# A four-layer graph network on one core: the last layer's transposes, moments and output passes rearranged

### Which function is being tuned?

```
h = jnp.maximum(_layernorm(x, axis=-1), 0.0)
msg_sum = jax.ops.segment_sum(h[src], dst, num_segments=N)
neigh_mean = msg_sum / jnp.maximum(deg, 1.0)[:, None]
h = jnp.einsum('nd,od->no', neigh_mean, Wl) + bl + jnp.einsum('nd,od->no', h, Wr)
mu = h.mean(axis=0)
var = h.var(axis=0)
h = (h - mu) * jax.lax.rsqrt(var + BN_EPS) * gamma + beta
x = x + jax.nn.relu(h)
```

### What does the change do?

In the last layer each of the five groups of the layer norm signals TensorE, which transposes it by itself, while VectorE goes on with the split. After the first range, its own mean over its 500 nodes is formed (one reduce, one small product on TensorE after the second range's sums) and kept as a shift. Each range's values less the shift are added into a small array of two blocks, their squares into another, as soon as the range is there; one reduce and one product of 192 columns at the end give both moments, and the variance is E[d^2] - E[d]^2. Mean and scale are folded into one factor and one addend per feature. GpSimd applies factor and addend to groups 3 and 4 (four passes), VectorE to groups 0 to 2, and VectorE makes the ReLU-and-add pass of all five.

```diff
@@ -59,6 +59,7 @@
 NEG_SLOPE, SOFTMAX_EPS = 0.2, 1e-16
 EXPONENT = 0x7F800000
 LN_SCALE = 4096.0
+BY_DVE = 3
 
 
 def build_program(nc, x, dst_tiles, src_tiles, dst_lanes, dst_runs, src_runs, src_last_steps, edge_attr_T, weights_T,
@@ -223,6 +224,7 @@
         TB = AR[0:D + 1, 6000:9125]
         TB_all = AR[:, 6000:9125]
         W_low = WT[:, 3, :]
+        DEV_SUMS = WT[0:P, 4:8, :].rearrange("p (s b) c -> p s b c", s=2)
         low_rest = AR[:, 4960:5960].rearrange("p (s n) -> p s n", s=2)
 
         TMP = [AR[0:P, 6000 + n0:6000 + n0 + nn // P * D].rearrange("p (b c) -> p b c", c=D) for n0, nn in PB]
@@ -335,6 +337,9 @@
         var_ready, std_ready = sem("var_ready"), sem("std_ready")
         y_ready, bn_sum = sem("y_ready"), sem("bn_sum")
         tb_ones = sem("tb_ones")
+        range_sum, shift_psum, spread, scale_ready, scaled_by_pool, moments_ready, moments_psum = (
+            sem("range_sum"), sem("shift_psum"), sem("spread"), sem("scale_ready"), sem("scaled_by_pool"),
+            sem("moments_ready"), sem("moments_psum"))
         out_ready, stored = sem("out_ready"), sem("stored")
 
         block = ctx.enter_context(nc.Block())
@@ -532,6 +537,13 @@
                 pool.wait_ge(abs_done, j + 1)
                 pool.tensor_tensor(v, v, dst_rows[:, k % 2, 0, 0:nn], ALU.add).then_inc(att_added, 1)
 
+            pool.wait_ge(scale_ready, 1)
+            for g in range(BY_DVE, NG):
+                h = H[:, G * g:G * g + G, :]
+                pool.tensor_tensor(h, h, bn_rows[:, 1:2, :].to_broadcast([P, G, D]), ALU.mult).then_inc(scaled_by_pool, 1)
+                pool.wait_ge(scaled_by_pool, 2 * (g - BY_DVE) + 1)
+                pool.tensor_tensor(h, h, bn_rows[:, 0:1, :].to_broadcast([P, G, D]), ALU.add).then_inc(scaled_by_pool, 1)
+
         @block.vector
         def _(dve):
             chain = [0]
@@ -630,7 +642,7 @@
             for own in CT_own:
                 link(dve.tensor_tensor(own, own, identb[:, :].unsqueeze(1).to_broadcast([P, own.shape[1], P]), ALU.add))
             dve.engine_nop().then_inc(ct_done, 1)
-            n_prod, n_chain = [0], [0]
+            n_prod, n_chain, n_ready = [0], [0], [0]
 
             def over_blocks(v, nb=B):
                 return v.unsqueeze(2).to_broadcast([P, nb, D])
@@ -660,7 +672,7 @@
                 link(dve.tensor_tensor(Y[:, bl, :], H[:, bl, :], H[:, bl, :], ALU.mult))
                 link(dve.tensor_reduce(lnv[:, bl], Y[:, bl, :], AX.X, ALU.add))
 
-            def layer_norm(known=False, signal=True):
+            def layer_norm(known=False):
 
                 if not known:
                     deviations(slice(0, B), B)
@@ -669,10 +681,8 @@
                 for g in range(NG):
                     bl = slice(G * g, G * g + G)
                     ins = dve.scalar_tensor_tensor(H[:, bl, :], H[:, bl, :], 0.0, over_blocks(lnv[:, bl], G), ALU.max, ALU.mult)
-                    if signal:
-                        ins.then_inc(h_ready, 1)
-                    else:
-                        link(ins)
+                    ins.then_inc(h_ready, 1)
+                    n_ready[0] += 1
 
             def blocks_of(k):
                 n0, nn = PB[k]
@@ -1080,29 +1091,61 @@
             dve.engine_nop().then_inc(layer_done, 1)
 
 
-            layer_norm(signal=False)
+            layer_norm()
+            dve.wait_ge(h_ready, n_ready[0])
             for k in range(len(PB)):
                 bl, nb = blocks_of(k)
                 link(dve.tensor_scalar(SPB[:, bl, 0:D], H[:, bl, :], LN_SCALE, None, ALU.mult))
                 dve.scalar_tensor_tensor(SPB[:, bl, D:2 * D], H[:, bl, :], LN_SCALE, SPB[:, bl, 0:D], ALU.mult, ALU.subtract
                                          ).then_inc(split_ready, 1)
-            dve.engine_nop().then_inc(h_ready, 1)
             link(dve.tensor_scalar(lnm[:, :], deg[:, :], 1.0, LN_SCALE, ALU.max, ALU.mult))
             link(dve.reciprocal(lnm[:, :], lnm[:, :]))
 
             def own_part(bl, ps, g):
                 dve.tensor_tensor(H[:, bl, :], ps, over_nodes(ROWS[:, 3:4, :], G), ALU.add).then_inc(prod_used, 1)
             products(own_part)
+            square_row = DEV_SUMS[:, 0, 0:1, :]
+            shift_row, mean_row, var_row = ROWS[:, 2:3, :], bn_rows[:, 0:1, :], bn_rows[:, 1:2, :]
 
             def mean_part(k, bl, nb, ps):
                 dve.tensor_tensor(TMP[k], ps, over_blocks(lnm[:, bl], nb), ALU.mult).then_inc(prod_used, 1)
                 dve.wait_ge(prod_used, n_prod[0] + 1)
                 link(dve.tensor_tensor(H[:, bl, :], TMP[k], H[:, bl, :], ALU.add))
+                if k == 0:
+
+                    dve.tensor_reduce(bn_rows[:, 0, :], H[:, bl, :].rearrange("p b c -> p c b"), AX.X, ALU.add).then_inc(range_sum, 1)
+                    dve.wait_ge(shift_psum, 1)
+                    link(dve.tensor_scalar(shift_row, PS[0:P, 3584:3584 + D].unsqueeze(1), 1.0 / (nb * P), None, ALU.mult))
+                    link(dve.memset(DEV_SUMS, 0.0))
+                link(dve.tensor_tensor(TMP[k], H[:, bl, :], over_nodes(shift_row, nb), ALU.subtract))
+                for s in range(2):
+                    for b in range(0, nb, 2):
+                        some = min(2, nb - b)
+                        link(dve.tensor_tensor(DEV_SUMS[:, s, 0:some, :], DEV_SUMS[:, s, 0:some, :], TMP[k][:, b:b + some, :], ALU.add))
+                    if s == 0:
+                        link(dve.tensor_tensor(TMP[k], TMP[k], TMP[k], ALU.mult))
             summed_products(mean_part)
             dve.wait_ge(ld_p, 16 * 14)
-            batch_norm(H, Y, ROWS[:, 0:1, :], ROWS[:, 1:2, :],
-                       use=lambda bl: dve.scalar_tensor_tensor(X[:, bl, :], H[:, bl, :], 0.0, X[:, bl, :], ALU.max, ALU.add
-                                                               ).then_inc(out_ready, 1))
+            dve.tensor_reduce(bn_rows[:, :, :], DEV_SUMS.rearrange("p s b c -> p s c b"), AX.X, ALU.add).then_inc(moments_ready, 1)
+            dve.wait_ge(moments_psum, 1)
+            link(dve.tensor_scalar(bn_rows[:, :, :], PS[0:P, 3584:3584 + 2 * D].rearrange("p (s c) -> p s c", s=2), 1.0 / N, None, ALU.mult))
+            link(dve.tensor_tensor(square_row, mean_row, mean_row, ALU.mult))
+            link(dve.tensor_tensor(var_row, var_row, square_row, ALU.subtract))
+            dve.tensor_scalar(var_row, var_row, 0.0, BN_EPS, ALU.max, ALU.add).then_inc(var_ready, 1)
+            link(dve.tensor_tensor(mean_row, mean_row, shift_row, ALU.add))
+            rsqrt(var_row)
+            link(dve.tensor_tensor(var_row, var_row, ROWS[:, 0:1, :], ALU.mult))
+            link(dve.tensor_tensor(mean_row, mean_row, var_row, ALU.mult))
+            dve.tensor_tensor(mean_row, ROWS[:, 1:2, :], mean_row, ALU.subtract).then_inc(scale_ready, 1)
+            dve.wait_ge(scale_ready, 1)
+            for g in range(NG):
+                bl = slice(G * g, G * g + G)
+                if g < BY_DVE:
+                    link(dve.tensor_tensor(H[:, bl, :], H[:, bl, :], over_nodes(var_row, G), ALU.mult))
+                    link(dve.tensor_tensor(H[:, bl, :], H[:, bl, :], over_nodes(mean_row, G), ALU.add))
+                else:
+                    dve.wait_ge(scaled_by_pool, 2 * (g - BY_DVE) + 2)
+                dve.scalar_tensor_tensor(X[:, bl, :], H[:, bl, :], 0.0, X[:, bl, :], ALU.max, ALU.add).then_inc(out_ready, 1)
 
         @block.tensor
         def _(pe):
@@ -1278,6 +1321,9 @@
                     for b in range(12, B):
                         last = rest(k, b)
                     last.then_inc(agg_psum, 1)
+                    if k == 1:
+                        pe.wait_ge(range_sum, 1)
+                        pe.matmul(PS[0:P, 3584:3584 + D], ones[:, :], bn_rows[:, 0, :], start=True, stop=True).then_inc(shift_psum, 1)
                 product(len(PB) - 1)
 
             pe.wait_ge(ld_w, 144)
@@ -1427,10 +1473,12 @@
                     if i == B - LEAD + 1:
                         dst_terms_rows(k + 1)
             out_transposed(len(DST) - 1)
-            transposes()
+            transposes(grouped=True)
             products(1, D)
             packed_sums()
-            sums_over_lanes(0, 1)
+            pe.wait_ge(moments_ready, 1)
+            pe.matmul(PS[0:P, 3584:3584 + 2 * D], ones[:, :], bn_rows[:, :, :].rearrange("p s c -> p (s c)"), start=True, stop=True
+                      ).then_inc(moments_psum, 1)
 
         @block.scalar
         def _(act):
```

### What did one profiled run look like?

One profiled execution on the slowest core, in us unless ns is written; L12 is line 12 of the kernel. 1 busy time (PEld: TensorE's weight loads), 2 busy tenths in 40 slices (PEclk: granted clock), 3 DMA queues, 4 the chain that ended last, 5 costly groups with the idle time before them and its releaser, 6 DMA issues.

```text
span 1795.2 us, 24710 instructions
## 1 busy us (share of the span) xinstructions
PE 1352.4 (75%) x6711; PEld 846.5 (47%) x6711; DVE 1294.3 (72%) x3751; ACT 730.6 (41%) x1254; POOL 795.8 (44%) x639
## 2 busy tenths in 40 slices
PE   3666667289898956699999999999505578877592
PEld 3333333245554546467776677767404332222351
DVE  8899999532323165879988999898445999996515
ACT  0477777234343420123333333333100579888100
POOL 5132232000000006888888888888530378887000
PEclk9888888689999975699999999999555589899696
DMA  0011111333232003244444444444320000000001
GB/s 22 29 45 44 48 44 35 116 113 110 71 106 70 23 13 82 65 109 123 119 118 118 121 124 120 118 119 124 110 75 5 0 1 1 0 1 1 3 1 27
DMA packets 94347, 115.45 MB, mean 64 GB/s; under 512 B 44685, under 2 KB 86470, under 8 KB 94271
## 3 DMA queue, kind: packets, MB, share of 16 engines
q1 hardware_dynamic: 60926, 84.38, 14.7%
q0 software_dynamic: 33344, 30.15, 7.7%
HBM read 63.71 MB, written 50.29 MB: 64 GB/s over the span
## 4 chain that ended last, share of the span: by engine, by line
DVE 43%; PE 24%; DMA 13%; issue 10%; POOL 5%; ACT 3%; DVEq 1%; SPq 1%; ACTq 0%; POOLq 0%
PE PS L1206 11%; DMA running_sums<-arena 7%; DVE arena L618 6%; DVE PS L1020 4%; DVE arena L619 4%; DVE X L619 4%; DMA arena<-src_part,counts_T 4%; DVE arena L1041 4%; POOL arena L512 3%; DVE arena L905 3%; DVE arena L881 2%; PE PS L1182 2%; PE PS L1244 2%; DVE arena L891 2%; POOL arena L523 2%
## 5 line engine op out<-in xcount | busy, mean ns | idle before, releaser
L512 POOL DMA_INDIRECT arena<-src_part,counts_T x345 | 437.9, 1269 | 105.2 <-issue 73.5
L533 POOL TENSOR_TENSOR arena<-arena 125x500 f32<-125x500 f32 (+1 forms) x175 | 196.2, 1152 | 134.1 <-ACT arena L1574 133.2
L1206 PE MATMUL PS<-counts_T,arena 125*96 125x500 f16 (+1 forms) x1050 | 213.8, 360 | 7.8 <-DVE arena L711 7.8
L1420 PE MATMUL PS<-arena 125*97 125x500 f32 (+1 forms) x350 | 179.0, 617 | 41.3 <-DVE arena L1041 34.8
L495 POOL DMA_INDIRECT dst_part_at_first_edge<-arena,row_of x25 | 34.7, 1387 | 391.5 <-DVEq L838 384.2
L1206 PEld LDWEIGHTS PS<-counts_T,arena 125*96 125x96 f16 x1050 | 118.8, 125 | 105.3 <-issue 32.4
L1549 ACT ACTIVATE arena<-arena 125x480 f32<-125x480 f32 x85 | 51.3, 604 | 266.7 <-DVE arena L929 266.7
L1360 PE MATMUL PS<-arena,counts_T 125*96 125x500 f16 x380 | 150.0, 395 | 12.1 <-DVE arena L881 12.1
L618 DVE TENSOR_SCALAR arena<-arena 125x125 bf16<-125x125 int16 x588 | 156.6, 266 | 2.1 <-PE PS L1139 1.5
L486 POOL DMA_INDIRECT arena<-dst_runs,row_of x50 | 71.9, 1439 | 186.1 <-ACT arena L1483 168.4
L743 DVE TENSOR_TENSOR arena<-PS,arena 125x384 f32<-125x384 f32 (+1 forms) x21 | 10.8, 515 | 192.1 <-PE PS L1217 192.1
(11 more groups left out here) (300 smaller groups left out, 2771.0 us busy)
## 6 DMA issues: line engine op xcount, KB each, us to landing
dst_part_at_first_edge<-zeros SPq DMA_DIRECT2D x120, 166.0 KB
arena<-dst_part_at_first_edge SPq DMA_DIRECT2D x85, 234.4 KB
running_sums<-arena SPq DMA_DIRECT2D x85, 234.4 KB
arena<-src_part,counts_T POOLq DMA_INDIRECT x345, 4.3
counts_T<-src_last_steps SPq DMA_DIRECT2D x21, 244.1 KB
lent_counts<-counts_T SPq DMA_DIRECT2D x1, 4577.6 KB
counts_T<-lent_counts SPq DMA_DIRECT2D x1, 4577.6 KB
arena<-edge_attr_T SPq DMA_DIRECT2D x104, 7.8 KB
```

Of the source, the lines that this page charges most:

```text
L512: pool.indirect_dma_start(out=Z[:, slot, k, :], out_offset=None, in_=P_dram, in_offset=bass.IndirectOffsetOnAxis(ap=src_idx[:, i * G + k:i ...
L533: pool.tensor_tensor(v, v, dst_rows[:, k % 2, 0, 0:nn], ALU.add).then_inc(att_added, 1)
L1206: last = pe.matmul(PS[0:D, 512 * (k % 2):512 * (k % 2) + nn], SPL[:, s, b, :] if isinstance(b, int) else SPL[:, s, bass.ds(b, 1), :].rearr ...
L1420: pe.matmul(PSO[k % 2][:, 0:nn], HS[:, i, :], att[:, j % SLOTS, 0:nn], start=i == 0, stop=i == B - 1).then_inc(att_psum, 1)
```

### What were the times without the change?

| what | us |
|---|---|
| median of three runs (lowest, highest) | 1804.15 (1803.9, 1805.33) |
| the profiled execution, its span in the profile | 1797.0, 1795.2 |
| busy over the span: PE, DVE, ACT, POOL | 1352.4, 1294.3, 730.6, 795.8 |

### What did the forecast say?

The prediction took the last layer as a single chain with one engine at work at a time. Its terms, 7.3 - 0.3 + 9.6 + 1.2 = 17.8 us less, gave 1786.3 us, range 1782.5 to 1790.

### Did it help?

The kernel now needs 0.67% less time.

The changed kernel takes 1789.2 us in the median of six runs (1786.36 to 1794.3), the kernel before 1803.02 us in six runs (1798.39 to 1805.33). The ratio is 0.9933 with a 95% interval of 0.9916 to 0.9949, so the change is worth 12.1 us (9.2 to 15.1; the ratio and its interval times 1803.02 us). That is faster, by less than 1% but clear of the scatter, and not by the 17.8 us forecast. The median itself lies just inside the forecast's range of 1782.5 to 1790 us, because the kernel before ran faster in its three later runs (1798.39 to 1802.13 us) than in the three that the forecast started from (1803.9 to 1805.33 us); the saving of 12.1 us is less than the 14.2 us that the range allowed at least (1804.15 less 1790), though its interval reaches 15.1. The profiled execution took 1786.36 us, its span is 1784.6 us.

A forecast was written before the change was run, and what follows sets the result against it.

The forecast's parts named there:

- the moments: Last layer, between sums and output passes: extra passes fit VectorE's idle time, factors near 1767.8 instead of 1777.44, 9.6 us less.
- the front: Start of the last layer: transposes by group let the sums start near 1686.6 instead of 1693.95, 7.3 us less.
- the output: End of the last layer: VectorE keeps eleven of fifteen passes, GpSimd takes four, 1.2 us less in all.
- the extra product: In the sums of the last layer: one small product more on TensorE, 0.3 us more.
- the fifth: Full range of the last layer, taken as the last: its passes on VectorE take 3.9 us from 1757.12.
- a pause of 1 us would not undo the clock: TensorE's products in the last layer: the clock, up after 6 us of transposes, should survive VectorE's late release.
- the strongest way to a slower kernel: TensorE pauses in the products, clock stays at 1.2 GHz, three ranges double: 31 us more, 1817 us; chance of slower 0.03.
- 0.5 us set aside for the last stores: End of the output: 0.5 us more because the last stores come closer together.
- the contention: Output passes: VectorE's eleven passes, 7.3 us alone, estimated at 8.2 us beside GpSimd.
- the 5.3 forecast: Output passes: GpSimd's four at 1.28 us each take 5.3 us and finish in time.

### Why the prediction missed

The forecast was 17.8 us less; measured were 12.1 us by ratio and 11.35 us in the last layer of the two traces. The direction was right, and so was the largest term, the moments. Two terms were not, the front (2.8 us too much) and the output (4.2 us too much), and both on the same side, so the saving came out below the 14.2 us that the range allowed at least.

The main cause of the gain is the new way to form the moments, mean and variance over the nodes. In the kernel before, two reduces of 4.16 us and two passes of 2.66 us over all nodes stood between the last sums and the output, with nothing beside them. The change takes the moments range by range while TensorE still sums, and 9.8 us went from that stretch (79.51 to 69.71 us). With the transposes by group alone and the old moments the stretch stayed at 79.51 us, and against that kernel the change with all output passes on VectorE, which differs from it in the moments and the row arithmetic behind them alone, has a last layer 9.4 us shorter. The prediction had 9.6 for the moments less 0.3 us for the extra product, 9.3: right, term and mechanism. The last full range, which the prediction calls the fifth and is the sixth, then took 3.9 us, as forecast.

The front, up to the second block of sums, was forecast at 7.3 us less and gave 4.5. Of the 2.8 us that were missing, 1.0 was gone when the sums started, 6.3 us earlier than before, and 1.8 went in their first twelve matmuls. Most of its mechanism was right: the transposes ran beside VectorE's split, and the products were held up once by VectorE. The step that failed is the judgement that a pause of 1 us would not undo the clock. The prediction named it as the strongest way to a slower kernel, with three whole ranges at half clock, and dismissed it because the clock was up when the products began. What happened is a small version of it: the clock was indeed up, but 1.7 us after TensorE resumed from a standstill of 0.88 us, the granted clock fell from 1.00 to 0.50 (2.4 to 1.2 GHz) and stayed there for about 7 us. With five extra matmuls in the standstill the clock stayed at 1.00 and the front took 31.04 us instead of 34.37: 3.3 us were lost to the clock, and without that the front gained 7.8. The Trainium skill, "TensorE: Matmul & The Clock Gate", Part 1, says that the throttled state is the default and activity releases it; the traces agree in so far as the clock stood at 0.50 through the split before the change, without a matmul, and rose in the course of the transposes (0.91 from 1678.00 to 1680.20 us after the change). The fall itself came within unbroken work, 1.7 us behind the gap after the change and 1.2 to 1.8 us behind it in the other traces with that gap.

The output was forecast at 1.2 us less and became 2.96 us more, so this term was wrong in sign and is the larger part of the miss, 4.2 us. Two steps failed in it. First, it was priced as VectorE's phase, with 0.5 us set aside for the last stores. Fifteen passes of 0.66 us fill 9.9 us, but the five stores behind them are 1.20 MB that move at about 91 GB/s, some 13 us, and from the first store on they set the end. That could be read in the kernel before, in the stretch of 7.8 us after VectorE's last pass, in which the DMA engines still moved 76 GB/s (last figure):

```profile
1787.40:1795.20 7.80, 0.00 (x0) 0.00 (x0) 0.00 (x0) 0.00 (x0) 0.00 (x0) 0.50 0.33 76
```

With GpSimd's four passes left out altogether VectorE was done 2.8 us sooner than with all fifteen, and the kernel ended no sooner: 17.71 and 17.70 us from the first output pass. So there was nothing to win from sharing the passes. Second, the contention was sized at 0.9 us in all (8.2 for 7.3), from a mean of 781 ns over three additions, of which one ran without GpSimd beside it (0.56 us) and the others took 1.02 and 0.77. Beside GpSimd's passes VectorE's took 1.53 to 1.64 us instead of 0.66, four of them, and two of these stood ahead of the first store. GpSimd's four took 6.4 us instead of the 5.3 forecast, still in time for VectorE. The first store went out 3.83 us after the first pass instead of 2.07, and the second was so late that the DMA engines ran dry for about a microsecond. With all passes on VectorE the first store went out at 2.07 us, and the stretch was back at 17.70 us against 20.69. The Trainium skill, "GPSIMD Engine Reference", Key points, says that GpSimd shares its SBUF interfaces with VectorE and contends with VectorE instructions that run in a 2-port mode or have two SBUF inputs. The trace agrees. All the slowed passes have two, and in the attention stage ahead of the last layer, beside GpSimd's additions, the 384-column operation that reads PSUM took 559 ns on average, its two neighbours that read SBUF twice 891 and 898:

```profile
L1069 DVE TENSOR_TENSOR X<-X,arena 125x384 f32<-125x384 f32 x2 | 1.8, 898 | 0.0
L1063 DVE TENSOR_TENSOR arena<-arena,node_row_params 125x384 f32<-125x384 f32 x2 | 1.8, 891 | 0.1
L1061 DVE TENSOR_TENSOR arena<-PS,lnm 125x384 f32<-125x384 f32 x2 | 1.1, 559 | 0.1
L1041 DVE TENSOR_SCALAR arena<-arena 125x4 f32<-125x4 f32 x1 | 0.9, 912 | 0.0
```

(Groups by line of the changed kernel, 1600 to 1656 us: count, busy time, mean ns, idle before.) The last line has one SBUF tensor as its input, beside one factor per partition, and with four columns it still took 912 ns beside GpSimd, so two inputs are not the only case; no run tells whether it was in a 2-port mode.

The sum of the measured parts, 4.51 + 9.80 - 2.96 = 11.35 us, is the difference of the two layers. The two spans differ by only 10.6 us, because the layer began 0.75 us later in the trace after the change. Not settled is whether the clock fell for the gap alone or for how little TensorE had done before it as well; no run here parts the two. A standstill of 0.78 us between transposes and products, with no second one behind it, brought no fall in the kernel before, nor with the transposes held until the split was done.

### What carries over to other kernels?

At the end of a kernel ask first what the last store waits for: here the stores together took longer than the passes that fed them, so only the time to the first store and a gapless supply counted, and helping with the later groups brought nothing. A second engine beside VectorE is no free worker: here four passes moved to GpSimd made four others 2.3 to 2.5 times as long. And a reordering that gets TensorE started early but leaves it waiting once in the middle may cost some microseconds at half clock behind that wait (3.3 us here); it is cheap to fill the wait and see.

### What did the runs show of the hardware?

- The five output stores, 3150 packets of under 512 bytes (rows of 96 fp32, 384 bytes), moved at a steady 90 to 93 GB/s with the DMA engines busy 0.38 of the time, whether GpSimd had part in the passes before them or not. The Trainium skill, "DMA: Bandwidth & Descriptors", Specifications, gives 512 bytes as the least transfer for line rate. All these packets are smaller; no run here stored larger ones, so none shows what size does to the rate.
- A 125x480 fp32 pass of VectorE with two SBUF inputs: 0.66 us alone, 1.53 to 1.64 us beside GpSimd; GpSimd's own 1.49 to 1.67 us. Two passes, one on each engine, took about 1.6 us together, VectorE alone does two in 1.38.
- TensorE's clock fell from 1.00 to 0.50 during unbroken work, 1.2 to 1.8 us after a standstill of 0.86 to 0.88 us, in every trace with that standstill, and was back after about 7 us; with the standstill filled, or with the products in one piece behind a standstill of 0.78 us, it did not fall. With all output passes on VectorE:

```profile
1688.44:1695.20 6.76, 6.76 (x29) 5.16 (x28) 1.97 (x3) 0.00 (x0) 0.00 (x0) 0.50 0.01 2
```
